# Second-choice sums of three batches placed in the attention stage, routing rows normalised on ScalarE, and merged mask matmuls

**Trace summary.** The page is one execution under the profiler, slowest core; times in us unless marked ns, Lnnn a source line. Parts: engine busy times, 40 slices in busy tenths (PEclk is TensorE's granted clock), DMA queues, the critical chain, the costliest instruction groups (busy, mean ns, idle before and its releaser), DMA issues. The chain is left out here.

```text
span 1698.6 us, 26324 instructions
## 1 busy us (share of the span) xinstructions
PE 1214.6 (72%) x9390; PEld 820.4 (48%) x9390; DVE 930.0 (55%) x2091; ACT 667.2 (39%) x1151; POOL 565.8 (33%) x606
## 2 busy tenths in 40 slices
PE   2489688697452967026999989998999994439660
PEld 1368478486342867012344444454444442439660
DVE  5557567565263325256677766766666733623242
ACT  4334244242011433002557656765666672114330
POOL 3522423414145544640033005102400101454445
PEclk8688789798555989556899999999999997559885
DMA  7300100000202333310000010001001002023333
GB/s 276 122 1 2 38 1 1 25 2 25 66 23 92 97 98 92 93 46 13 19 8 8 8 45 8 14 1 52 3 12 32 8 1 66 25 91 105 94 90 92
DMA packets 102688, 80.48 MB, mean 47 GB/s; under 512 B 9120, under 2 KB 93344, under 8 KB 102176
## 3 DMA queue, kind: packets, MB, share of 16 engines
q1 hardware_dynamic: 94368, 61.97, 12.3%
q0 software_dynamic: 8192, 16.79, 3.5%
HBM read 36.52 MB, written 38.01 MB: 44 GB/s over the span
## 5 line engine op out<-in xcount | busy, mean ns | idle before, releaser
L1826 DVE TENSOR_REDUCE att_mx<-att_ps 128x1 f32<-128x512 f32 (+3 forms) x608 | 383.4, 660 | 160.8 <-PE att_ps L1716 114.7
L1594 ACT ACTIVATE att_prob<-att_ps 128x1024 f32<-128x1024 f32 (+3 forms) x384 | 297.8, 811 | 205.9 <-PE att_ps L1728 144.8
L1713 PE MATMUL att_ps<-att_kT,att_q1T 128*128 128x512 bf16 (+3 forms) x768 | 240.8, 343 | 30.3 <-DVE att_mx L1826 10.8
L1725 PE MATMUL att_ps<-att_q2T,att_kT 128*128 128x512 bf16 (+3 forms) x768 | 194.8, 330 | 1.8 <-ACT att_prob L1594 1.2
L979 POOL DMA_INDIRECT moe_fetched<-results,moe_fetch_i x128 | 129.5, 1011 | 122.2 <-DMA results<-moe_ys 62.9
L1713 PEld LDWEIGHTS att_ps<-att_kT,att_q1T 128*128 128x128 bf16 x768 | 74.5, 98 | 197.7 <-DVE att_mx L1826 145.2
L1739 PE MATMUL att_pso<-att_prob,att_v 128*32 128x512 f32 (+3 forms) x1536 | 164.9, 502 | 0.0
L970 POOL DMA_INDIRECT slots<-moe_rows,moe_place_i x128 | 123.4, 964 | 110.7 <-DVE moe_place_i L1208 41.4
L1245 DVE TENSOR_TENSOR moe_hid<-moe_gated,moe_ps_u 128x256 f32<-128x256 f32 (+1 forms) x128 | 62.2, 486 | 168.5 <-ACT moe_gated L1023 114.0
L1489 POOL CAST att_qm_rows<-att_nm 128x32 bf16<-128x32 f32 x48 | 15.6, 326 | 371.2 <-DVE att_nm L1835 367.0
L1728 PE MATMUL att_ps<-att_mask,att_identb 128*128 128x128 bf16 x512 | 102.5, 221 | 0.0
(11 more groups left out here) (269 smaller groups left out, 2461.2 us busy)
## 6 DMA issues: line engine op xcount, KB each, us to landing
slots<-fw_zeros SPq DMA_DIRECT2D x2, 5120.0 KB, 29.0
moe_xs<-slots SPq DMA_DIRECT2D x32, 320.0 KB
results<-moe_ys SPq DMA_DIRECT2D x32, 192.0 KB
moe_xb<-x SPq DMA_DIRECT2D x8, 512.0 KB, 5.2
results<-moe_ys SPq DMA_DIRECT2D x32, 128.0 KB
att_kT<-att_kT_all SPq DMA_DIRECT2D x64, 64.0 KB, 2.0
fw_xb<-in_x SPq DMA_DIRECT2D x16, 128.0 KB, 2.4
fw_xc<-in_x SPq DMA_DIRECT2D x16, 128.0 KB, 2.5
```

Source lines behind the costliest of these rows:

```text
L1594: nc.scalar.activation(prob[(2 * n + pair) % 4][:, :, 0:size], ps2[pair][:, :, 0:size], ACT.Exp, scale=SCORE_SCALE).then_inc(exp_done, 1)
L1713: last = nc.tensor.matmul(out, q1T[t % 2][:, j * P:(j + 1) * P], kT[t][h + k][:, 512 * c:512 * c + size], start=True, stop=not diagonal)
L1725: last = nc.tensor.matmul(ps2[pair][:, h, 0:size], kT[t][2 * pair + h][:, i * P:(i + 1) * P], q2T[t % 2][:, first:first + size], start=Tru ...
L1826: nc.vector.reduce_max(mx[:, c, j, h:h + g], ps1[unit % 2][:, 0:g * size].rearrange("p (g n) -> p g n", g=g), AX.X).then_inc(max_done, 1)
```

**Starting point.**

- time, median of 3 runs (lowest to highest): 1698.55 us (1697.15 to 1701.88)
- profiled execution: own time, span: 1700.42 us, 1698.6 us
- granted TensorE clock, mean: 0.83 of full speed
- busy: PE, DVE, ACT, POOL: 1214.6, 930.0, 667.2, 565.8 us
- first expert stage, start of its first load to the barrier: from 453.99 us to about 724.7 us
- attention stage: from 724.75 us to about 1424 us

**Reference program.**

```python
x = x + attn_a(layernorm(x), ...)
x = x + ffn(layernorm(x), ...)
x = x + attn_b(layernorm(x), ...)
x = x + ffn(layernorm(x), ...)

# ffn: 8 experts, two choices for each token, a list of at most 1280 tokens for each expert and choice
probs = softmax(xf @ gate_w.T)
top_p, top_i = top_k(probs, 2)
w = top_p / (sum(top_p) + 1e-9)
keep = (my_rank < capacity)            # rank of the token in its expert's list
out = sum over e of comb[:, e] * ((silu(x @ gate[e].T) * (x @ up[e].T)) @ down[e].T)

# attn_b
scores = where(causal, Q @ K.T / sqrt(8), -1e10)
y = softmax(scores) @ V                # 4 batches, 16 heads, 1024 x 1024
out = y @ Wo.T + bo
```

**Modification.** It has three parts. First, the first expert stage fetches and adds the second choices of batch 0 only, stores that batch and ends. Those of batches 1, 2 and 3 are fetched by GpSimd, added by VectorE and stored by SyncE inside the first part of the attention stage: the fetches behind the first normalisation, behind the first copies of queries and behind the first stacked maxima, the additions in steps 0, 5 and 8 of the first slot. The input rows and the shares outlive the expert stage for this, and the fetches land in attention tiles that are not yet, or no longer, in use. The second expert stage keeps its ending. Second, in both expert stages ScalarE normalises the rows of batches 1 to 3 (scale and bias from GpSimd), where VectorE did it between its probabilities. Third, where a masked block is 128 wide, the mask of all heads in the unit (4 in a maxima step, 2 in an exponential step) is written by one broadcast matmul ahead of the scores; the two heads of such an exponential step then share one PSUM bank.

```diff
+class LateSums:
+    def __init__(self, nc, ctx, results, x_out):
+        sb = lambda n, shape, dt=F32: ctx.enter_context(nc.sbuf_tensor(f"late_{n}", shape, dt))
+        sem = lambda n: ctx.enter_context(nc.semaphore(f"late_{n}"))
+        tile_count = TOKENS // P
+        self.nc, self.results, self.x_out = nc, results, x_out
+        self.xb = sb("xb", [P, tile_count, D])
+        self.fetched = {}
+        self.share = sb("share", [P, tile_count, 2])
+        self.fetch_i = [sb(f"fetch_i{b}", [P, TILES, 2], I32) for b in range(BATCH)]
+        self.rows_fetched = [sem(f"rows_fetched{b}") for b in range(BATCH)]
+        self.rows_summed, self.rows_stored = sem("rows_summed"), sem("rows_stored")
+    def fetch(self, pool, b):
+        for j in range(TILES):
+            pool.indirect_dma_start(self.fetched[b][:, j * D:(j + 1) * D], None, self.results, bass.IndirectOffsetOnAxis(ap=self.fetch_i[b][:, j, 1:2], axis=0)).then_inc(self.rows_fetched[b], 16)
+    def add(self, dve, b):
+        dve.wait_ge(self.rows_fetched[b], TILES * 16)
+        dve.drain()
+        for j in range(TILES):
+            t = b * TILES + j
+            last = self.nc.vector.scalar_tensor_tensor(self.xb[:, t], self.fetched[b][:, j * D:(j + 1) * D], self.share[:, t, 1:2], self.xb[:, t], ALU.mult, ALU.add)
+        last.then_inc(self.rows_summed, 1)
+    def store(self, sp, b):
+        sp.wait_ge(self.rows_summed, b + 1)
+        sp.dma_start(self.x_out.rearrange("b (j p) d -> b p j d", p=P)[b], self.xb[:, b * TILES:(b + 1) * TILES]).then_inc(self.rows_stored, 16)
...
-def expert_stage(nc, name, x_in, x_out, slots, results, gate_w, weights, consts):
+def expert_stage(nc, name, x_in, x_out, slots, results, gate_w, weights, consts, late=None):
...
-        xb = sb("xb", [P, TILE_COUNT, D])
+        xb = late.xb if late else sb("xb", [P, TILE_COUNT, D])
...
-        fetch_i = [sb(f"fetch_i{b}", [P, tiles, 2], I32) for b in range(quarters)]
-        share = sb("share", [P, TILE_COUNT, 2])
+        fetch_i = late.fetch_i if late else [sb(f"fetch_i{b}", [P, tiles, 2], I32) for b in range(quarters)]
+        share = late.share if late else sb("share", [P, TILE_COUNT, 2])
...
-        fetched = [sb(f"fetched{k}", [P, TILE_COUNT, D]) for k in range(2)]
+        fetched = [sb("fetched0", [P, TILE_COUNT, D]), sb("fetched1", [P, TILES if late else TILE_COUNT, D])]
+        if late:
+            late.fetched[0] = fetched[1][:].rearrange("p j d -> p (j d)")
...
+            if late:
+                late.store(sp, 0)
+                sp.wait_ge(late.rows_stored, 16)
+                return
...
-                nc.gpsimd.tensor_tensor(rstd[:, b], vareps[:], negh[:], ALU.pow).then_inc(rstd_done, 1)
+                power = nc.gpsimd.tensor_tensor(rstd[:, b], vareps[:], negh[:], ALU.pow)
+                if b == 0:
+                    power.then_inc(rstd_done, 1)
+                else:
+                    pool.drain()
+                    nc.gpsimd.tensor_tensor(shift[:, b], mv[:, b, :, 0], rstd[:, b], ALU.mult)
+                    pool.drain()
+                    nc.gpsimd.tensor_scalar(shift[:, b], shift[:, b], -1.0, None, ALU.mult).then_inc(rstd_done, 1)
...
+                if late and k == 1:
+                    late.fetch(pool, 0)
+                    return
...
+            def normalize(b):
+                act.wait_ge(rstd_done, b + 1)
+                for j in range(tiles):
+                    t = b * tiles + j
+                    last = nc.scalar.activation(rows[:, t], xb[:, t], ACT.Identity, bias=shift[:, b, j:j + 1], scale=rstd[:, b, j:j + 1])
+                last.then_inc(xn_done, 1)
+
             copy_xt(0)
+            normalize(1)
             for b in range(quarters):
+                if b == 1:
+                    normalize(2)
+                if b == 2:
+                    normalize(3)
...
-            def normalize(b):
-                dve.wait_ge(rstd_done, b + 1)
+            def normalize_first():
+                dve.wait_ge(rstd_done, 1)
                 for j in range(tiles):
-                    t = b * tiles + j
-                    last = nc.vector.tensor_scalar(rows[:, t], xb[:, t], mv[:, b, j, 0:1], rstd[:, b, j:j + 1], ALU.subtract, ALU.mult)
+                    last = nc.vector.tensor_scalar(rows[:, j], xb[:, j], mv[:, 0, j, 0:1], rstd[:, 0, j:j + 1], ALU.subtract, ALU.mult)
                 last.then_inc(xn_done, 1)
...
                 probabilities(b)
-                if b + 1 < quarters:
-                    normalize(b + 1)
                 normalize_probabilities(b)
...
+                if late and k == 1:
+                    late.add(dve, 0)
+                    return
...
+        mask_f = turned2[0][:].rearrange("p (a j) r -> p a (j r)", a=4)[:, 0:2]
...
-        yT = sb("yT", [P, SEQ])
+        yT = late.xb[:, 0:TILES].rearrange("p j d -> p (j d)")
+        late.fetched.update({1: y[:].rearrange("p j d -> p (j d)"), 2: yT, 3: xT[:]})
...
+        LATE_ADDS = {0: 1, 5: 2, 8: 3}
...
+        def pair_scores(pair, size):
+
+            if size > P:
+                return ps2[pair][:, :, 0:size]
+            return ps2[pair][:, 0, 0:2 * size].rearrange("p (h n) -> p h n", h=2)
...
             place_keys(first_count("k next"), 1)
+            late.store(sp, 1)
             place_keys(first_slot.count("k"), 2)
+            late.store(sp, 2)
+            late.store(sp, 3)
+            sp.wait_ge(late.rows_stored, BATCH * 16)
...
             rsqrt(0)
+            late.fetch(pool, 1)
...
             copy_queries(1, 1)
+            late.fetch(pool, 2)
             stack_maxima(0, 0)
+            late.fetch(pool, 3)
...
-                nc.scalar.activation(prob[(2 * n + pair) % 4][:, :, 0:size], ps2[pair][:, :, 0:size], ACT.Exp, scale=SCORE_SCALE).then_inc(exp_done, 1)
+                nc.scalar.activation(prob[(2 * n + pair) % 4][:, :, 0:size], pair_scores(pair, size), ACT.Exp, scale=SCORE_SCALE).then_inc(exp_done, 1)
...
                     pe.wait_ge(max_done, G * QUAD_UNITS + unit + 1)
+                    scores = ps1[unit % 2][:, 0:g * size].rearrange("p (g n) -> p g n", g=g)
+                    masked_at_once = size == P
+                    if masked_at_once:
+                        nc.tensor.matmul(scores, identb[:], mask[:, 0].unsqueeze(1).broadcast_to([P, g, P]), start=True, stop=False)
                     for k in range(g):
-                        out = ps1[unit % 2][:, k * size:(k + 1) * size]
-                        last = nc.tensor.matmul(out, q1T[t % 2][:, j * P:(j + 1) * P], kT[t][h + k][:, 512 * c:512 * c + size],
-                                                start=True, stop=not diagonal)
-                        if diagonal:
-                            last = nc.tensor.matmul(out[:, size - P:size], identb[:], mask[:, 0], start=False, stop=True)
+                        last = nc.tensor.matmul(scores[:, k], q1T[t % 2][:, j * P:(j + 1) * P], kT[t][h + k][:, 512 * c:512 * c + size],
+                                                start=not masked_at_once, stop=(k == g - 1) if masked_at_once else not diagonal)
+                        if diagonal and not masked_at_once:
+                            last = nc.tensor.matmul(scores[:, k, size - P:size], identb[:], mask[:, 0], start=False, stop=True)
                     last.then_inc(s1_done, 1)
 
             def exp_step(G, t, n, pair):
...
                 pe.wait_ge(exp_done, G * (2 * STEPS) + (2 * n + pair) + 1)
+                scores = pair_scores(pair, size)
+                masked_at_once = size == P
+                if masked_at_once:
+                    nc.tensor.matmul(scores, identb[:], mask[:, 1].unsqueeze(1).broadcast_to([P, 2, P]), start=True, stop=False)
                 for h in range(2):
-                    last = nc.tensor.matmul(ps2[pair][:, h, 0:size], kT[t][2 * pair + h][:, i * P:(i + 1) * P], q2T[t % 2][:, first:first + size],
-                                            start=True, stop=(i < 4 * c))
-                    if i >= 4 * c:
-                        last = nc.tensor.matmul(ps2[pair][:, h, 0:P], identb[:], mask[:, 1], start=False, stop=True)
+                    last = nc.tensor.matmul(scores[:, h], kT[t][2 * pair + h][:, i * P:(i + 1) * P], q2T[t % 2][:, first:first + size],
+                                            start=not masked_at_once, stop=(h == 1) if masked_at_once else i < 4 * c)
+                    if i >= 4 * c and not masked_at_once:
+                        last = nc.tensor.matmul(scores[:, h, 0:P], identb[:], mask[:, 1], start=False, stop=True)
                 last.then_inc(s2_done, 1)
 
...
+                    if S.first and n in LATE_ADDS:
+                        late.add(dve, LATE_ADDS[n])
...
-        expert_stage(nc, "moe1", x1, x2, slots[0], results[0], router, weights, consts)
-        causal_attention_stage(nc, x2, x3, att_qkv, att_bias, att_out, att_out_bias, consts)
+        with ExitStack() as both:
+            late = LateSums(nc, both, results[0][1], x2)
```

(12 more changed lines are left out.)

**Effect.** Run time went down by 2.2%.

The changed kernel takes 1661.71 us (median of 8 runs, 1654.85 to 1669.37) where the kernel before took 1698.44 us in its 8 runs beside it (1696.46 to 1701.88). The ratio is 0.978, with a 95% interval of 0.976 to 0.980: some 37 us less, with 33 to 42 us inside the interval. The profiled execution took 1666.23 us, its span is 1663.6 us.

The account below looks back on a forecast made before the run. The prediction counted three places: the first expert stage's end, routing, and attention's masks. From 1698.5 us it took 30.1, 17 and 4 and added 5 for work moved into attention: 1652 us, range 1641 to 1665 us.

Parts of the forecast that it names:

- the bare end of the first expert stage: End of the first expert stage: with only batch 0 fetched, added and stored, it ends some 30.1 us earlier.
- The charge: Attention's beginning: 4 us of the 6.6 us of moved sums, plus 1 us for fetches beside key copies.
- routing: Both expert stages: without normalisations on VectorE, places come earlier and scatters run nearly back to back; 8.5 us each, 17 us.
- The merged masks: Attention's 128-wide masked blocks: fewer weight loads and switches of weights on TensorE give 4 us back.
- a granted clock that stays low at attention's start: Attention: sums and batch 1's later load stall TensorE; a tenth more on 700 us, about 1715 us; slower given 0.02.

**Why the prediction was right in direction and range, and where its sum was off.**

The prediction was 1652 us, with 1641 to 1665 us as the range; 1661.7 us was measured. The mechanism that carries the result was right. Three terms of the sum were mis-sized, by 13 us together, all to the hopeful side.

**The main cause: the second choices of three batches left the bare end of the first expert stage.** Before, nothing ran there but GpSimd's fetches with VectorE's sums behind them, and the way from the first store of the rows to attention's first load took 35.34 us. It takes 6.30 us now, 29.0 us less where I had said 30.1. With this part alone that way took 5.85 us, and the kernel is 22 us faster (ratio 0.987, interval 0.983 to 0.991, that is 15 to 29 us; the medians differ by 27 us).

**What it gives back.** The prediction charged 5 us to attention for the sums between its maxima and the fetches beside its key copies. Attention took 695.44, 692.92 and 696.11 us in the three kernels that kept the old ending (the one before, and two with only the normalisation or only the masks changed), and 699.73, 698.53 and 700.07 us in the three with the new one (all parts, the ending alone, and all parts with the scatters held back): 4.6 us more in the mean. The charge was right in size. The price lies between VectorE's first three negations of maxima, one for each four heads. The first such stretch, with two groups of sums of 2.19 us each in it, went from 35.05 us to 36.88 us with all parts and 37.65 us with the ending alone changed; the second, with the third group, from 41.7 us in the three kernels with the old ending to 43.0 us in the three with the new one. The first stretch also depends on the granted clock: it took 32.15 us with the normalisation alone changed, where the clock stayed full in it, and this is most of what makes the 692.92 us. The kernel before and the changed one both had 10.2 us at half the full clock there, and between these two the three groups cost 3.1 us. So 3.1 to 4.6 us were paid for 6.6 us of sums, and a third to a half of their time hides in VectorE's idle time. The fetches themselves cost nothing that shows: no sum waits for one, and attention took 80.6 to 81.2 us to its first negation in all six kernels.

**The term that was most mis-sized: routing.** I took GpSimd's waits between the scatters of the batches, 4.64 and 5.18 us, for the effect of the normalisations in VectorE's order, and counted 8.5 us for each of the two expert stages. 4.5 and 4.6 us came, and with the normalisation alone on ScalarE the whole kernel is 10 us faster (ratio 0.994, interval 0.991 to 0.997), not 17. The waits held more than the normalisations, and part of it grew when these were gone. VectorE stood 4.57 and 4.27 us at the rank sums of batches 1 and 2 (of 0 to 3), waiting for TensorE's ranks, the tokens' positions in the lists. Some 2 us of either wait were TensorE's own way: it first turns and routes the next batch, for which it needs that batch's normalised rows. The other 2.75 and 2.24 us lie behind the end of the rank matmuls, while GpSimd's scatters ran or had just stopped.

This second part is what I had at nothing, and it did not go. With VectorE relieved, the rank sum of batch 1 starts 0.60 us behind its matmuls. But the places of batch 1 now come before the scatters of batch 0 have run out, so two rows of eight scatters join into one of 16 without a pause, and the rank sum of batch 2 starts 7.34 us behind its matmuls (of which it waits 6.24 us), with GpSimd standing 6.00 us behind it. In the five kernels whose scatters run beside the ranks the pattern is the same in both expert stages: where at most five scatters of such a row had started when the matmuls ended, VectorE went on at most 0.7 us behind them; where seven or more had, it went on 2.2 to 7.4 us behind them, and always 1.4 to 2.9 us after the row's last scatter had ended on GpSimd. With the scatters held back until all places were computed, it was 0.04 us for batches 0 to 3, and the last places came 56.5 us after the stage's start, not 65.5 us. So the scatters hold up the chain that feeds them, and a faster chain makes their rows longer. From the first scatter to the first list's load, 32 scatters in one go took 41.7 us; in the kernel before it was 51.0 us, so 9.3 us went in waits, and in the changed one 47.6 us, so 5.9 us still do. That is the 3.4 us gained there; about 1.1 us more came from the first scatter starting 30.5 us after the stage's start, where it was 31.6 us.

**The merged masks gave nothing.** I had estimated 4 us from weight loads and switches of weights. With this part alone the ratio is 1.000 (interval 0.998 to 1.002). The four score and four mask matmuls of a unit took 0.44 us before, that is 55 ns for each 128 columns with weights loaded anew every time, and the merged ones take 0.44 us as well. The columns streamed are the same, and the time is too. The Trainium skill says otherwise in "TensorE: Matmul & The Clock Gate", section "Back-to-back issue gap", where pairs of a weight load and a matmul of 128 columns are given about 81 ns each; by that figure, as an estimate, the merging would have paid. The same section gives about 56 ns for such a matmul by itself and says that this leaves out the weight load. The trace has 55 ns at the full granted clock with the weight loads in it, and it decides.

**The sum again, with what was measured:** 29.0 us from the ending, 9.1 us from the routings, nothing from the masks, 4.6 us given back, makes 33.5 us, at the lower edge of what the runs allow (33 to 42 us). The three parts run alone add up to 32 us by their ratios, to 37 us by their medians. The few microseconds that are left lie within the differences between executions: of the work that no kernel here changes, the fast-weight stage took from 447.08 to 455.98 us in the six profiled executions, and the first expert products, to the first store, from 151.10 to 161.86 us.

**The way in which the time could have ended slower did not come.** I had named a granted clock that stays low at attention's start, with a tenth more on a stage of 700 us, and about 1715 us; 1652 and 70 us make 1722 us, so that sum was wrong as well. The granted clock was 0.86 of full speed in the first slot, both before (805.5 to 843 us) and after (772 to 809 us), with 10.2 us at half the full clock in either, and full in the 80 us from 860 us before and from 827 us after.

What stays open is how the scatters delay the ranks. For batch 2 of the changed kernel, the record of TensorE's last matmul for them ends at about 502.2 us and VectorE goes on at 509.49 us; the trace's record of TensorE's signal itself stands at 509.46 us, and the last scatter's landing is recorded at 507.87 us. The Trainium skill says in "Perfetto Trace Analysis", section "Summary: the profiler window per engine type", that a matmul's end is an estimate and the passing on of its signal is in no row. The trace agrees that no row shows the delay. An estimated end alone does not explain 7.3 us, since the signal of the same matmuls stands 0.01 to 0.02 us behind the row's end where the scatters were held back. Two more records bear on it. The signal of TensorE's router matmuls, which run just ahead of the rank matmuls, stands at 509.36 us, 0.10 us ahead of that of the ranks, where the two are 0.6 to 0.7 us apart with no scatter running: that speaks for signals that piled up and were let go together, and against matmuls that were done late. And VectorE's own instructions had gaps of 0.3 to 1.1 us between 499.8 and 503 us, put down to no other engine, of which the kernel with the scatters held back shows none at the same instructions. Neither proves it: whether the making of descriptors or their transfers hold up the signals, no run here tells.

**What to carry to other kernels.**

At the seam between two stages, ask which part of the last work the next stage's first step needs; the rest can be fetched and added inside engines' idle time there, and here a third to a half of the moved VectorE time was free. Before a wait is put down to an operation that stands in front of it, read what the late engine itself waited for (4.57 us beside the 2.13 us of the operation blamed), and how long after the end of the work waited for it went on (2.75 us): that last part stays when the operation is moved, and here it grew to 7.34 us. Merging matmuls gained nothing here, where eight matmuls of 128 columns already took as long from start to start (0.44 us) as the merged ones with the same columns.

**What the runs showed of the hardware.**

- While GpSimd issues indirect scatters in a row, one each 1.26 us, signals from TensorE to VectorE came late: VectorE went on 2.75 and 2.24 us (before), 7.34 us (changed) and 7.4 and 5.3 us (normalisation alone) behind the end of the rank matmuls, 1.4 to 2.9 us after the row's last scatter had ended on GpSimd. Near the beginning of a row (at most five scatters in) it was at most 0.7 us, and with no scatters 0.04 us.
- At the full granted clock, bf16 matmuls of 128 columns with 128 x 128 weights loaded anew for each started 0.055 us apart, eight in a row, and the same columns in merged matmuls with five weight loads instead of eight took the same 0.44 us, so the weight loads were hidden altogether.
- ScalarE took 3.18 us for eight normalisations of 128 x 128 float32 out of SBUF with a scale and a bias for each partition, VectorE 2.13 us for eight of the same size.
